# Two transformer layers on one core: the weight spread in one transfer, a first stage reordered around its row scatters, and narrower matmuls

**Profile.** The page is one execution under the profiler, slowest core; times in us unless marked ns, Lnnn a source line. Parts: engine busy times, 40 slices in busy tenths (PEclk is TensorE's granted clock), DMA queues, the critical chain, the costliest instruction groups (busy, mean ns, idle before and its releaser), DMA issues.

```text
span 1151.9 us, 20662 instructions
## 1 busy us (share of the span) xinstructions
PE 981.1 (85%) x6131; PEld 779.6 (68%) x6164; DVE 835.3 (73%) x1959; ACT 719.5 (62%) x1400; POOL 448.0 (39%) x506
## 2 busy tenths in 40 slices
PE   2555059999838999999999988989999999999998
PEld 1444059999825767677777666767777777777776
DVE  2888637777658887878776666868787878786855
ACT  1444035555436777778777666777777677676765
POOL 0077770000065655556553403334343333333333
PEclk9765579999959999999999999999999999999999
DMA  7111112222120110101100013141414140404040
GB/s 228 23 42 42 69 58 63 63 60 65 51 60 19 29 29 22 36 20 28 29 25 15 1 42 83 35 98 29 105 29 105 23 112 19 114 18 116 18 116 10
DMA packets 60511, 61.85 MB, mean 54 GB/s; under 512 B 16480, under 2 KB 54784, under 8 KB 58368
## 3 DMA queue, kind: packets, MB, share of 16 engines
q1 hardware_dynamic: 56320, 52.27, 18.2%
q0 software_dynamic: 4096, 8.40, 2.3%
HBM read 45.90 MB, written 14.75 MB: 53 GB/s over the span
## 4 chain that ended last, share of the span: by engine, by line
PE 49%; DMA 15%; ACT 8%; DVE 7%; issue 6%; POOL 3%; SPq 1%; DVEq 0%; POOLq 0%; ACTq 0%
DMA cwB<-cwd 11%; PE ps L1794 3%; PE ps L1858 3%; POOL xs L582 3%; DMA cwd<-cwS 3%; PE ps L1841 2%; PE ps L2017 2%; PE ps L1739 2%; PE ps L1740 2%; PE ps L2018 2%; PE ps L1819 2%; PE ps L2019 2%; PE ps L1720 2%; PE ps L1728 2%; PE ps L1721 2%
## 5 line engine op out<-in xcount | busy, mean ns | idle before, releaser
L733 POOL TENSOR_TENSOR hl<-h,hh 128x512 fp32r<-128x512 f32 x128 | 165.5, 1293 | 319.2 <-ACT hh L986 319.2
L986 ACT ACTIVATE hh<-h 128x512 fp32r<-128x512 f32 (+1 forms) x264 | 165.0, 625 | 35.6 <-DVE h L1597 34.2
L1496 DVE TENSOR_REDUCE nm<-ps 128x4 f32<-128x512 f32 (+1 forms) x128 | 116.4, 952 | 40.7 <-PE ps L1841 40.3
L1597 DVE TENSOR_TENSOR h<-sg,ps 128x512 f32<-128x512 f32 x160 | 108.4, 678 | 36.9 <-ACT sg L974 35.4
L637 POOL DMA_INDIRECT yg<-ys,gps x64 | 62.3, 974 | 176.0 <-issue 165.4
L2017 PE MATMUL ps<-hh,wh 128*128 128x512 f32 x256 | 105.4, 412 | 26.2 <-DVE hl L1604 25.1
L974 ACT ACTIVATE sg<-ps 128x512 f32<-128x512 f32 x160 | 95.7, 598 | 50.1 <-PE ps L1997 49.6
L1597 DVE TENSOR_TENSOR h<-ps,cwB 128x512 f32<-128x512 f32 x96 | 65.8, 685 | 65.7 <-ACT ps L974 40.4
L1995 PE MATMUL ps<-xh,wh 128*128 128x512 f32 x256 | 105.9, 413 | 0.0
L1604 DVE TENSOR_TENSOR hl<-h,hh 128x512 fp32r<-128x512 f32 (+1 forms) x136 | 93.1, 685 | 12.9 <-ACT hh L986 12.8
L1996 PE MATMUL ps<-xl,wh 128*128 128x512 f32 x256 | 102.4, 400 | 0.0
(11 more groups left out here) (322 smaller groups left out, 2711.0 us busy)
## 6 DMA issues: line engine op xcount, KB each, us to landing
cwB<-cwd SPq DMA_DIRECT2D x32, 768.0 KB
xb<-xs SPq DMA_DIRECT2D x72, 64.0 KB, 1.8
ys<-yb SPq DMA_DIRECT2D x72, 64.0 KB, 1.6
cwd<-cwS SPq DMA_DIRECT2D x8, 384.0 KB
x_res<-in_L_attn_x_dram SPq DMA_DIRECT2D x4, 512.0 KB, 6.1
wst<-in_L_ffn_W_up_dram SPq DMA_DIRECT2D x32, 64.0 KB, 2.2
wst<-in_L_ffn_W_down_dram SPq DMA_DIRECT2D x32, 64.0 KB, 1.9
out_dram<-y SPq DMA_DIRECT2D x8, 256.0 KB, 12.2
```

The source lines that it names most:

```text
L733: pool.tensor_tensor(hl4[:, u % 3, :], h4[:, u % 3, :], hh4[:, u % 3, :].bitcast(F32), op=ALU.subtract).then_inc(u_hlp, 1)
L986: act.activation(hh4[r, u % 3, :], h4[r, u % 3, :], ACT.Copy).then_inc(u_hh, 1)
L1496: ins = dve.tensor_reduce(nm[:, u, 4 * g:4 * g + 4], o, axis=AX.X, op=ALU.max, negate=True)
L1597: dve.tensor_tensor(h4[:, u % 3, :], first, second, op=ALU.mult).then_inc(u_h, 1)
```

**Starting point.**

- time, median of 3: 1154.4 us
- profiled execution: 1153.74 us, span 1151.9 us, granted clock 0.932
- busy: PE, DVE, ACT, POOL: 981.1, 835.3, 719.5, 448.0 us
- chain that ended last: PE 49%, DMA 15%, ACT 8%, DVE 7%, issue 6%, POOL 3%

**Reference program.**

```python
x = x + _L0_attn_ref(_layernorm(x), W1, b1, W2, b2, W3, b3, A)   # first stage
#   B = x @ W2 + b2;  C = x @ W3 + b3;  delta = softplus(x @ W1 + b1)
#   y = einsum('bln,bldn->bld', C, x[..., None] * einsum('bld,bln->bldn', delta, B))
x = x + _L0_ffn_ref(_layernorm(x), Wr, Wg, Wu, Wd)               # stage two, low half: 9 experts of width 352, top 2
#   out = sum over the two experts e of  w_e * (silu(x @ Wg[e]) * (x @ Wu[e])) @ Wd[e]
x = x + _L1_attn_ref(_layernorm(x), Wk, Wq, Wv, Wu, kln, qln)    # turns: 16 sequences, 16 heads of 8, q and k normed, causal
x = x + _L1_ffn_ref(_layernorm(x), centroids, biases, ...)       # last stage: 64 experts of width 64, top 8, and a shared one
```

**Modification.** SyncE loads the first quarter of x, waits for the small weights, which ScalarE's queue now brings, and then loads expert weights and the other quarters in turn. The rows to be scattered are normed straight into a buffer of three slots. In the rounds the arithmetic of the positions stands ahead of softplus on VectorE, the first norm of rounds 1 to 3 is done by ScalarE, and the weights are split into high and low parts in nine pieces: the high ones on ScalarE in rounds 0 and 1, four low ones on VectorE in round 1 and five behind the last scatter. In the low half's down projection the low part of the hidden values meets only the high part of the weights (128 columns in place of 256: the product of the two low parts is dropped); in the turns a transpose by an identity writes 128 columns in place of 256 with zeros added. In the last stage `cwS` goes out in four transfers, and each half of `cwB` comes back in one over 128 partitions where there were two over 64. The diff, cut:

```diff
-            for i in range(4):
-                n = NT // 4
+            def load_x(i):
+                n = NT // NR
                 sp_.dma_start(x_res[:, i * n:(i + 1) * n, :], x_tok[:, i * n:(i + 1) * n, :]).then_inc(x_in[i], 16)
-            for o, src in ((0, W1), (D, W2), (D + N, W3)):
-                sp_.dma_start(w123[:, o:o + src.shape[1]], src).then_inc(small_in, 16)
-            for r in range(2):
-                for o, src in ((0, b1), (D, b2), (D + N, b3)):
-                    n = src.shape[0]
-                    sp_.dma_start(bias[:, r, o:o + n],
-                                  src.rearrange("(a n) -> a n", a=1).broadcast_to([P, n])).then_inc(small_in, 16)
-            sp_.dma_start(wr_s[:, :], Wr).then_inc(small_in, 16)
-
-            for dst, src in ((stg, Wg), (stu, Wu)):
-                sp_.dma_start(dst[:, :].rearrange("p (e i) -> p e i", e=E1), src.rearrange("e d i -> d e i")).then_inc(w1_in, 16)
+
+            load_x(0)
+            sp_.wait_ge(small_in, 16 * 7)
+            sp_.dma_start(stg[:, :].rearrange("p (e i) -> p e i", e=E1), Wg.rearrange("e d i -> d e i")).then_inc(wg_in, 16)
+            load_x(1)
+            sp_.dma_start(stu[:, :].rearrange("p (e i) -> p e i", e=E1), Wu.rearrange("e d i -> d e i")).then_inc(wu_in, 16)
+            load_x(2)
+            load_x(3)
             for j in range(JC - 1):
-                sp_.dma_start(stv[:, :, j, :], Wd[:, j * P:(j + 1) * P, :].rearrange("e p d -> p e d")).then_inc(w1_in, 16)
+                sp_.dma_start(stv[:, :, j, :], Wd[:, j * P:(j + 1) * P, :].rearrange("e p d -> p e d")).then_inc(wd_in, 16)
             sp_.dma_start(stv[0:R1, :, JC - 1, :],
-                          Wd[:, (JC - 1) * P:I1, :].rearrange("e p d -> p e d")).then_inc(w1_in, 16)
+                          Wd[:, (JC - 1) * P:I1, :].rearrange("e p d -> p e d")).then_inc(wd_in, 16)
 
...
             sp_.wait_ge(tails_in, 16 * E1)
             for b in range(4):
                 load_block(b, b)
+            sp_.wait_ge(w_lo, 9)
             for j, w in enumerate((WqT, WkT, WvT)):
                 sp_.dma_start(wqkv[:, j * D:(j + 1) * D], w).then_inc(c_in, 16)
...
+            G = NB // 2
+
             def spread_rows(t):
 
                 sp_.wait_ge(d_cw, t + 1)
-                sp_.dma_start(cwd[t % 2].rearrange("r (e t) -> e r t", t=TT),
-                              cwS[0:EB, :].unsqueeze(1).broadcast_to([EB, CWR, TT])).then_inc(rows_out, 16)
-                sp_.wait_ge(rows_out, 16 * (t + 1))
-                halves_of = cwd[t % 2].rearrange("r (two x) -> r two x", two=2)
-                G = NB // 2
+                for g in range(2):
+                    for half in range(2):
+                        sp_.dma_start(cwd[t % 2, g, half].rearrange("r (e t) -> e r t", t=TT),
+                                      cwS[half * NB + g * G:half * NB + (g + 1) * G, :].unsqueeze(1).broadcast_to(
+                                          [G, CWR, TT])).then_inc(rows_out, 16)
+                sp_.wait_ge(rows_out, 64 * (t + 1))
                 for g in range(2):
                     if t == 0 and g == 1:
                         sp_.wait_ge(c_F6, B + 1)
                     if t > 0:
                         sp_.wait_ge(u_h, (t - 1) * NP2 + 9 + 2 * (g * G + G - 1))
-                    for half in range(2):
-                        sp_.dma_start(cwB[half * F2:(half + 1) * F2, g * G:(g + 1) * G, :].rearrange("p u t -> p (u t)"),
-                                      halves_of[:, half, g * G * TT:(g + 1) * G * TT].unsqueeze(1).broadcast_to(
-                                          [CWR, F2 // CWR, G * TT])).then_inc(rows_in[g], 16)
+                    sp_.dma_start(cwB[:, g * G:(g + 1) * G, :].rearrange("p u t -> p (u t)"),
+                                  cwd[t % 2, g].rearrange("h r x -> (h r) x").unsqueeze(1).broadcast_to(
+                                      [2 * CWR, F2 // CWR, G * TT])).then_inc(rows_in[g], 16)
 
...
 
                 pool.wait_ge(ps2, r + 1)
-                pool.wait_ge(xo_r, 2 * r + 2)
+                pool.wait_ge(xn2, 2 * r + 2)
                 apart(pool, pool_passed)
                 for j in range(RT):
                     for c in range(K1):
                         pool.indirect_dma_start(
                             out=xs, out_offset=bass.IndirectOffsetOnAxis(ap=posi[:, r % 2, j, c:c + 1], axis=0),
-                            in_=xo[:, r % 2, j, :], in_offset=None).then_inc(scat[r % 2], 16)
+                            in_=xo[:, r % 3, j, :], in_offset=None).then_inc(scat[r % 2], 16)
 
...
+            for o, src in ((0, b1), (D, b2), (D + N, b3)):
+                act.dma_start(bias[0:1, o:o + src.shape[0]], src.rearrange("(a n) -> a n", a=1)).then_inc(small_in, 16)
+            for o, src in ((0, W1), (D, W2), (D + N, W3)):
+                act.dma_start(w123[:, o:o + src.shape[1]], src).then_inc(small_in, 16)
+            act.dma_start(wr_s[:, :], Wr).then_inc(small_in, 16)
...
+                def scaled(s):
+
+                    for j in range(s * SUB, s * SUB + SUB):
+                        ins = act.activation(xn[:, s, j % SUB, :], x_res[:, k * RT + j, :], ACT.Identity,
+                                             scale=rstda[:, j:j + 1], bias=nba[:, j:j + 1])
+                    ins.then_inc(xn1, 1)
...
                 if one:
+                    if k > 0:
+                        dve.wait_ge(x_in[k], 16)
                     round_stats(own1, t1, mv1, (sta, mva))
-                    if k == 0:
-                        for i in range(1, 4):
-                            dve.wait_ge(x_in[i], 16)
                 if two:
-                    normed(xm, t2, mvb, rstdb, rs2, r, xn2)
-                if one:
+                    if r >= 3:
+                        dve.wait_ge(scat[(r - 3) % 2], SCATTERED * ((r - 3) // 2 + 1))
+                        apart(dve, dve_passed)
+                    normed(xo[:, r % 3, :, :].rearrange("p (s j) d -> p s j d", s=2), t2, mvb, rstdb, rs2, r, xn2)
+                if k == 0:
                     normed(xn, t1, mva, rstda, rs1, k, xn1)
-                w_low(stg[:, cols], wgh[:, cols], wgl[:, cols], 0)
-                w_low(stu[:, cols], wuh[:, cols], wul[:, cols], 1)
-                w_low(stc[:, chunks, :], wd2[:, chunks, 0, :], wd2[:, chunks, 1, :], 2)
+                elif one:
+                    dve.wait_ge(rs1, k + 1)
+                    dve.scalar_tensor_tensor(nba[:, 0:RT], mva[:, :, 0], -1.0, rstda[:, :], ALU.mult, ALU.mult).then_inc(nb1, 1)
+                if k == 1:
+                    for piece in range(4):
+                        w_low(piece)
                 logits()
                 top(0)
                 equal_top(0)
@@ -1212,6 +1245,11 @@
                 first_of(1)
                 picked(1)
                 selected()
+                ranked()
+                counted()
+                placed()
+                positions()
+                rows_of_lists()
                 softplus(0)
                 one_plus()
                 made = times_x(0)
@@ -1221,17 +1259,11 @@
                 both_weights()
                 added(0, 2, made)
                 added(0, 3, made)
-                ranked()
                 softplus(1)
-                counted()
                 made = times_x(1)
-                placed()
-                added(1, 0, made)
-                added(1, 1, made)
-                positions()
-                added(1, 2, made)
-                added(1, 3, made)
-                rows_of_lists()
+                for j in range(SUB):
+                    added(1, j, made)
+                assert not two or own2.n == DVE_2, own2.n
...
+
+            for s in range(2):
+                dve.wait_ge(scat[s], SCATTERED * (NR // 2))
+            for piece in range(4, 9):
+                w_low(piece)
 
...
-                if two:
-                    for s in range(2):
-                        transposed(xm, 6, s, xn2, r, tr2)
-                for s in range(2):
+                def turned_first(s):
                     if one:
-                        transposed(xn, 0, s, xn1, k, tr1)
+                        transposed(lambda j: xn[:, s, j, :], 0, s, xn1, k, tr1)
+
+                def turned_second(s):
+                    if two:
+                        transposed(lambda j: xo[:, r % 3, s * SUB + j, :], 6, s, xn2, r, tr2)
+
+                def logits(s):
                     if two:
                         pe.wait_ge(tc2, 2 * r + s + 1)
                         for j in range(SUB):
                             ins = pe.matmul(bank[6 + s][:, j * 16:j * 16 + E1], xmT[:, s, j, :], wr_s[:, :],
                                             start=True, stop=True)
                         ins.then_inc(lg2, 1)
-                for s in range(2):
+
+                def mixed(s):
                     if one:
                         pe.wait_ge(tc1, 2 * k + s + 1)
                         for j in range(SUB):
@@ -1684,6 +1724,16 @@
```

(123 more changed lines are left out.)

33 lines of the change are left out of this document (13 added, 20 removed).

**Effect.** The kernel now needs 2.4% less time.

The kernel after takes 1127.26 us (median of ten runs, 1124.71 to 1128.44) where the kernel before takes 1154.13: a ratio of 0.9759, with a 95% interval of 0.9733 to 0.9784. The profiled execution, a run of its own, took 1129.62 us.

A forecast was written before the change was run, and what follows sets the result against it. The prediction took GpSimd's scatters to limit the first stage, TensorE the low half and turns, and waits for spread weights to delay the last stage's tiles: 1154.4 - 14 - 7 - 15 = 1118 us, range 1098 to 1137.

The forecast's parts named there:

- the three terms: Gains forecast for the first stage, 14 us, the narrow matmuls, 7, and the spread of the weights, 15.
- the first stage: Stage ended by GpSimd's 64 row scatters: first scatter some 12 us earlier, last 15, about 1 given back: 14 us.
- the narrow matmuls: Stage two's low half and turns: 216 and 384 matmuls from 256 columns to 128, 11 ns each: 7 us.
- the spread of the weights: Last stage, eight tiles waiting for spread weights: weights net about 5 us earlier, 13 us plus 2 for the clock: 15.
- the way back: Last stage, spread weights from DRAM, 16.48 us before: one transfer over all partitions, expected about twice as fast.
- the way out: Last stage, spread weights to DRAM, 3.88 us before: in four pieces, expected slower by some 2 us.
- half of its 25.1 us of idle time: Last stage: about half TensorE's idling on split hidden values follows the spread weights, the rest the gates' table loads: 13 us.
- a slower clock after the first tile's gap: Last stage: 2 us more gained, on top of the 13 from idle time.
- gaps between the rounds would close: First stage: with this, the last scatter was expected 15 us earlier, the first some 12.
- the cause put first: First stage: one quarter of x loads first and small weights leave the queue's head, listed first towards a scatter 12 us earlier.
- The five weight splits behind the scatters: End of the first stage: splits standing between scatters and expert blocks, giving about 1 us back.
- the way to the other side: Narrow matmuls slower than wide: 0.1 us on each of 600, 60 us, kernel 1185; slower by over 1%: chance 0.03.

**Why the prediction was right, and where its sizes were off.**

**The outcome.** The change was forecast to bring the kernel to 1118 us, within 1098 to 1137; it brought it from 1154.1 to 1127.3. The direction and the three places were right, and each of the three terms was too large. For the first stage 14 us were forecast, for the narrow matmuls 7 and for the spread of the weights 15; measured are 10.1, 4.2 and 12.3, each by a kernel with that part alone put back to what it was (1137.4, 1131.4 and 1139.6 us). They add up to 26.6 us of the 26.9, partly by luck, as single runs of the kernel with the old first stage lie between 1134.6 and 1143.6. The main cause of the outcome is that waits got shorter ahead of an engine that works as long as before: TensorE is busy 984.3 us after and 981.1 before. The largest part is the spread of the expert weights, without which the kernel after takes 1139.6 us.

**The spread.** The forecast had the way back over all partitions about twice as fast, the way out some 2 us slower, and the weights there about 5 us earlier. All three sizes were wrong. In the second tile the way out went from 3.9 to 8.0 us and the first half of the way back from 16.5 to 11.5, so from the first store to the use of the weights it takes 19.5 us in place of 21.1. In the three tiles that still wait for them it takes 17.6 to 19.5 us, where in the eight tiles before it took 20.0 to 21.2. The waits had been short, 1.9 to 4.4 us each, and they fell from 24.8 us over eight tiles to 4.7 over three.

How much of that TensorE would get back was put at half of its 25.1 us of idle time on the split hidden values, 13 us, with 2 more for a slower clock after the first tile's gap. With the old spread put back alone that idle time is 26.2 us in place of 16.7, so 9.5 us follow the spread. The clock is not shown to be part of it: with the old spread, too, the granted clock is 0.83 of full speed from 660 to 680 us and 1.00, the level of 2.4 GHz, from 680 to 740. What stands in its place is that the matmuls that wait for the hidden values take 412 ns on average in place of 406, which is 1.4 us for the 256 of them. Together this is the 10.9 us by which the span of that trace is longer; the median is 12.3 longer.

That the new form of the load makes the way back faster was right and is shown: with two loads of 64 partitions in place of the one of 128, and everything else as after, DMA is 0.51 busy at 113 GB/s in place of 0.98 at 213, VectorE waits 56.3 us for the weights, and the kernel takes 1187.7 us, more than before the change. The Trainium skill, on the page DMA: Bandwidth & Descriptors (Rules for kernel authors, the row on using all 16 engines), says that the slowest dimension of the access patterns sets how many of the 16 engines a transfer uses. These traces agree in direction: that dimension went from 8 rows to 16 on the way back, and the share from 0.51 to 0.98; on the way out it went from 24 to 6, and the share from 0.48 to 0.26. No run changes that dimension by itself. The loss on the way out was forecast at 2 us and measured 4.1.

**The first stage.** The forecast took the first scatter 12 us earlier and the last one 15, as gaps between the rounds would close; measured are 11.2 and 13.0. So the size came out nearly right, but not by that step. The gaps widened: scatters of the second, third and fourth round wait 3.94, 4.42 and 1.58 us for positions where before they waited 0.82, 2.20 and nothing. The forecast also read the scatters of before as 1.27 us apart, each waiting only for the one before it. Sixty-four at that pace need 80 us, and the trace has 93 from the first to the last. Besides the waits, three scatters of 4.50, 3.48 and 3.77 us, where others take 0.97, stood in between, each beside three weight splits on VectorE. After the change there are none of these, all scatters together take 63.9 us in place of 72.4, and this outweighs the 7 us by which the waits are longer. The last round's positions came only 5.9 us earlier; its scatters came 14.2 earlier (117.17 against 131.42), because they no longer queue behind other scatters. That the splits made these scatters long is not shown: with five splits moved back beside the scatters one scatter took 1.06 us longer, and the kernel 1126.8 us, no more than before that.

What sets the pace after is the round and no longer the scatters. A round of 16 scatters takes 20.4 us, while the first three rounds start 24.4 and 24.6 us apart; TensorE's granted clock in these two stretches is 0.58 on average, so mostly the lower of its levels, 1.2 GHz.

Also wrong is the cause put first, that the first quarter of x is loaded ahead and the small weights leave the head of the queue: with all loads in the old order the kernel took 1128.8 us. Two other parts give most of it. Biases that are loaded into one row, where six broadcasts wrote 128 rows each, let the first bias matmul start at 11.5 us in place of 19.1; with the broadcasts back the last scatter came 5.5 us later and the time rose by 4.6. With the position arithmetic back among the softplus work the last scatter came 5.8 us later and the kernel took 1133.3 us, 6.0 more. The first normalisation on ScalarE and TensorE's new order were not tested apart. The five weight splits behind the scatters were priced at 1 us and take about 2.7: the last scatter is 13.0 us earlier, the second expert block 10.4.

**The narrow matmuls.** It was forecast that half the columns would save little, 11 ns per matmul by the means of two other shapes, and not be slower. The direction holds: with the wide ones back the kernel took 1131.4 us. A matmul of 128 columns is not half as long as one of 256: the transposes of q went from 295 to 275 ns, and a block of the low half from 2.12 to 2.06 us, 20 ns for each of its three narrowed matmuls. So each saves more than the 11 ns, and all 600 save less than the 7 us: 2.4 of the 4.2 us stand at the end of the low half, 3.9 at the end of the turns. The forecast counted every matmul as if it lay on the path; where the rest is lost was not traced. Narrow matmuls that take longer, the way to the other side, do not occur.

**What to carry to other kernels.**

Before a transfer is split or joined, compare what share of the DMA engines it keeps busy in the window in which it runs: here the same 3 MB took 0.98 of them in one form and 0.51 in another, and cutting the other direction into pieces lost 4.1 of the 5.0 us that this gained in the tile looked at. Waits of a few us per tile go with a small gain, and what comes back is close to the idle time of the engine that sets the stage (9.5 us here, 10.9 in the span), not the length of the waits (25). Where a row of like pieces ends a stage, compare their number times the usual length with the time from the first to the last: here 80 us against 93, and the difference held the three long scatters that no row of the forecast showed. In a start that waits for many small loads, look for the broadcast that writes the same few values to every partition ahead of the one that is waited for.

**What was not expected of the hardware.**

- Six small broadcasts cost the start 7.5 us: TensorE waited that long for the last small weight, which landed 8.4 us after its issue behind them. With one-row loads in their place, in the same queue and order, only a weight load waited, 0.3 us.
- With two loads in place of one, waits in the last stage cost more than their length. With 56.7 us of TensorE's idle time in place of 16.7, 40 more, the kernel is 60.4 us longer; the granted clock of the whole run is 0.902 in place of 0.920 (from 780 to 1080 us 0.91 to 0.95 in place of 0.97 to 0.98), and the 512-column matmul on the hidden values that came late took 425 ns on average in place of 406.
- VectorE's weight splits beside GpSimd's scatters lengthened one scatter by 1.06 us in one run; in the kernel before, scatters of 4.50, 3.48 and 3.77 us, of 0.97 otherwise, coincide with such splits and end 0.84 to 0.85 us behind the last of them. Whether the splits are the cause there is open.
